# Gated rows scattered by token inside the expert stage, and the residual's bias added before the last stage

## The chip, the cores and the metric

The kernel runs on one core of a Trainium2 chip. The metric is the time of one execution on the device in microseconds (us), the median of several runs; less is better. A profile is one further execution, recorded by the hardware; times in it count from its first instruction. PE is TensorE, PEld its weight loads, DVE VectorE, ACT ScalarE, POOL GpSimd, SP SyncE; a q behind the name is the engine's sequencer, which issues DMAs.

## The reference

Eight images of 3x256x256 become grey images, their edge strengths `h` (256 rows of 256 per image), then one layer of attention and a mixture of experts. All in fp32:

```
h = edges(gray(x))                                   # 8 x 256 x 256
h = h + attention(layernorm(h))                      # 16 blocks of 16 rows per image, softmax inside a block
n = layernorm(h)
scores = softmax(n @ Wg.T); top two experts of 8 per token, weights w1, w2 = their scores / their sum
for e in range(8):
    a, b = split(n @ W1[e].T + b1[e])                # 256 -> 2 x 512
    out += comb[:, e] * ((a * sigmoid(b)) @ Wo.T + bo)   # 512 -> 256
h = h + out
```

There are 2048 tokens, so 4096 token-expert pairs.

## The kernel before

*Front (11 steps of a pipeline over 8 images).* Convolution, attention, both layer norms and the gate run for different images at the same time; TensorE's order is written out by hand, step by step. The sum `h` of an image (`h_all`, four buffers) is stored to the DRAM tensor `resid` by SyncE. The normalised rows `xn2` (256 numbers each) are scattered by GpSimd with indirect DMAs (`scatter`, L661) into `rows_in` in DRAM, once for each of the token's two experts, so that every expert's rows lie together; place numbers come from VectorE (`topk_places`, L891 to L894). In parallel the expert weights are loaded and split into a high and a low part (`w1_hi`, `w1_lo`), as every product is made of three fp32r passes.

*Drain and tables.* The last three steps only drain the pipeline. VectorE then makes tables (L964 to L1007): which expert each tile of 128 rows belongs to, where its rows start, where the gated rows of each token will lie (`gated_i`). SyncE and ScalarE fill the padding behind each expert's rows (`zero_behind`, L298) and load the first rows when all scatters have landed (`first_rows`, L316).

*Expert stage (39 tiles of 128 rows, as many as can be needed; here 36 hold rows and three are padding).* Per tile: SyncE loads the rows (`load_next`, L304) when the transposes of the tile two earlier are done; TensorE transposes them (L1239); ScalarE rounds the high part (L571); VectorE subtracts for the low part (`e_low`, L1015); TensorE makes 12 products of 512 columns (`e_product`, L1254); VectorE adds the bias to both halves (`e_gate`, L1023 and L1025); ScalarE takes the sigmoid (L578); VectorE multiplies (`e_out`, L1030, two buffers); SyncE stores the 256 KB to `rows_gated` (L403), in the order of tiles. During this stage GpSimd waits until the weights of the first experts are done with, and then loads all of `resid` into `res_in` (L696), which lies over them.

*Last stage (16 token tiles).* When the stores of the real tiles have landed (L703), GpSimd gathers for each token tile the rows of its first and its second expert with two indirect DMAs (L710) into `top1` and `top2`. These lie over the weights of the first seven experts. Then: ScalarE scales the first (`c_first`, L609), VectorE adds the scaled second (`c_sum`, L1057), TensorE transposes (L1278), ScalarE and VectorE split (`c_high` L604, `c_low` L1062), TensorE multiplies by `Wo` (12 products of 256 columns, L1286). VectorE adds `bo` times the sum of the weights to the residual (`c_bias`, L1068) and then the product (`c_result`, L1076); SyncE stores the result (L437). Four gathers of a kind are in flight at most (`NB`).

Of the kernel before, what the change touches and what calls it, by code (L numbers as in the profile page):

```python
# [30 lines left out]
P = 128  # L31
# [9 lines left out]
REGION = IMAGES * SIZE + P  # L41
MAX_TILES = (IMAGES * SIZE * TOP + EXPERTS * (P - 1)) // P
# [9 lines left out]
C_UP = C_HALO + 2  # L52
# [4 lines left out]
def shape_constants():  # L57
# [14 lines left out]
    c[9:18, C_HALO + 1] = 1.0  # L72
    return c


def build(nc, x, scharr, wqT, wkT, wvT, bq, bk, bv, wgT, w1T, b1, woT, bo, consts, zeros, out):
    ctx = ExitStack()
    with ctx:
        _build(nc, ctx, x, scharr, wqT, wkT, wvT, bq, bk, bv, wgT, w1T, b1, woT, bo, consts, zeros, out)


def _build(nc, ctx, x, scharr, wqT, wkT, wvT, bq, bk, bv, wgT, w1T, b1, woT, bo, consts, zeros, out):
# [14 lines left out]
    def sem(name):  # L97
# [3 lines left out]
    rows_in = nc.dram_tensor("rows_in", (ROWS, D), F32, kind="Internal").ap()  # L101
    rows_gated = nc.dram_tensor("rows_gated", (2 * MAX_TILES * P, H), F32, kind="Internal").ap()
# [10 lines left out]
    w1_hi, res_in, top1 = overlaid(  # L113
        EXPERTS * WE, [("w1_hi", EXPERTS * WE, F32R)], [("res_in", TILES * D, F32), ("top1", TILES * H, F32)])
    w1_lo, w1_raw_all, top2, result_all, weighed_all = overlaid(
        EXPERTS * WE, [("w1_lo", EXPERTS * WE, F32R)], [("w1_raw", EXPERTS * WE, F32)],
        [("top2", TILES * H, F32), ("result", NB * D, F32), ("weighed", NB * H, F32)])
    RES_EXPERTS = -(-TILES * D // WE)
    assert TILES * (H + D) <= LAST and TILES * H + NB * (H + D) <= LAST
    result = result_all[:, :].rearrange("p (b d) -> p b d", b=NB)  # L120
    weighed = weighed_all[:, :].rearrange("p (b h) -> p b h", b=NB)
    front_w, _ = overlaid(
        6 * 2 * P + 2 * 2 * KD * D, [("front_w", 6 * 2 * P + 2 * 2 * KD * D, F32R)],
        [("below", 2 * KH * D + 2 * H, F32R)])
    band = front_w[:, 0:12 * P].rearrange("p (g q o) -> p g q o", g=2, q=6)
    wqk = front_w[:, 12 * P:].rearrange("p (w g k e) -> p w g k e", w=2, g=2, k=KD)
    wo_h = front_w[:, 0:2 * KH * D].rearrange("p (g k e) -> p g k e", g=2, k=KH)
# [8 lines left out]
         ("bias_r", 2 * D + P, F32R), ("xn2_2", 2 * D, F32)])  # L136
# [13 lines left out]
    work = sb("work", [P, 5888])  # L150
    h_all = work[:, 0:2048].rearrange("p (b t w) -> p b t w", b=4, t=2)
    xn2 = [work[:, 2048:2560].rearrange("p (t w) -> p t w", t=2), work[:, 2560:3072].rearrange("p (t w) -> p t w", t=2),
           xn2_2[:, :].rearrange("p (t w) -> p t w", t=2)]
    xn2T = work[:, 3072:3584].rearrange("p (k n) -> p k n", k=KD)
# [122 lines left out]
    def live(u):  # L277
        return 0 <= u < IMAGES
# [27 lines left out]
    def first_rows(queue, j):  # L306
# [5 lines left out]
        for n in range(3):  # L312
            queue.wait_ge(res_stored[n], 16 * IMAGES // 4)
# [1015 lines left out]
```

## Time and profile before

| | us |
|---|---|
| median of 3 runs (lowest, highest) | 337.92 (337.91, 339.46) |
| the profiled execution: its own time | 339.71 |
| the profiled execution: span from first to last instruction | 337.9 |
| busy in the span: PE, DVE, POOL, ACT | 282.9, 229.6, 144.8, 136.1 |

The span is what the views of the profile show. A busy engine is not the bound by being busy; the chain of waits tells which wait ended last. Its shares: TensorE 66%, DMA 11%, DVE 6%, POOL 6%. The stages lie about so: front to 126 us, drain and tables to 170, expert stage to 290, last stage to the end.

### The profile page before, as it was taken

The numbers are of one execution on the slowest core, as the hardware profiler recorded it, in microseconds if no ns is written. First come the engines' busy times: TensorE is split into PE (matmuls) and PEld (weight loads), VectorE is DVE, ScalarE is ACT, GpSimd is POOL, SyncE is SP. The second block draws the span as 40 slices with busy tenths as digits, with TensorE's granted clock in tenths as the row PEclk, the third lists the DMA queues.
The fourth block names the chain that finished last, engine by engine and source line by source line (L and its number), as shares of the span: only waits on it lengthen the run. The fifth ranks groups of instructions, "written<-read, shape, count | busy, mean of one in ns | idle before, by whom it ended". The sixth has DMA issues, their size and how long they took to land.

```text
span 337.9 us, 6731 instructions
## 1 busy us (share of the span) xinstructions
PE 282.9 (84%) x1523; PEld 231.4 (68%) x1524; DVE 229.6 (68%) x632; ACT 136.1 (40%) x279; POOL 144.8 (43%) x216
## 2 busy tenths in 40 slices
PE   0457999999999998642089999999999999599786
PEld 0335778888788887531068887888888887397675
DVE  4953356667576467567327887788887879687785
ACT  1333466574663646542122233232333324354441
POOL 0008267497785677777800054000000002777760
PEclk9975899999999999965559999999999999879999
DMA  6485273372842554379614369433453432878882
GB/s 203 139 303 174 87 267 106 133 211 91 257 140 92 179 193 156 127 254 326 214 31 134 123 178 324 142 128 122 150 181 134 140 138 80 274 223 260 254 246 84
DMA packets 34182, 59.10 MB, mean 175 GB/s; under 512 B 5120, under 2 KB 22162, under 8 KB 33810
## 3 DMA queue, kind: packets, MB, share of 16 engines
q1 hardware_dynamic: 27792, 43.38, 38.3%
q0 software_dynamic: 4864, 14.69, 14.0%
q10 hardware_dynamic: 1506, 0.81, 0.9%
q8 instruction: 8, 0.13, 0.2%
q14 instruction: 12, 0.10, 0.1%
HBM read 40.09 MB, written 22.41 MB: 185 GB/s over the span
## 4 chain that ended last, share of the span: by engine, by line
PE 66%; DMA 11%; DVE 6%; POOL 6%; issue 5%; SPq 4%; ACT 1%; POOLq 0%; DVEq 0%; ACTq 0%
PE bank L1254 29%; PE both L1112 10%; PE bank L1121 7%; POOL top L710 5%; DMA top<-rows_gated,gated_i 5%; PE bank L1212 4%; PE both L1239 3%; DMA work<-rows_in 2%; PE bank L1140 2%; PE both L1115 2%; PE bank L1131 2%; SPq L366 2%; PE bank L1223 2%; PE bank L1174 1%; PE bank L1210 1%
## 5 line engine op out<-in xcount | busy, mean ns | idle before, releaser
L1254 PE MATMUL bank<-w_hi,xT 128*128 x312 | 107.5, 409 | 0.8 <-DVE xT L1015 0.8
L1254 PEld LDWEIGHTS bank<-w_hi,xT 128*128 128x128 f32 x312 | 59.9, 192 | 13.2 <-issue 1.4
L1254 PE MATMUL bank<-w_lo,xT 128*128 x156 | 62.1, 398 | 0.0
L578 ACT ACTIVATE work<-work 128x512 f32<-128x512 f32 x39 | 24.6, 632 | 82.5 <-DVE work L1023 82.5
L1112 PE MATMUL both<-gray_r,front_w 128*128 128x512 f32 x144 | 43.1, 451 | 15.0 <-DVE gray_r L770 15.0
L633 POOL TENSOR_TENSOR w_lo<-w_raw,w_hi 128x256 fp32r<-128x256 f32 x64 | 49.3, 801 | 0.0
L1112 PEld LDWEIGHTS both<-gray_r,front_w 128*128 128x128 f32 x144 | 29.4, 214 | 21.6 <-issue 13.0
L710 POOL DMA_INDIRECT top<-rows_gated,gated_i x32 | 32.3, 1009 | 9.6 <-issue 8.2
L1025 DVE TENSOR_TENSOR work<-bank,b_all 128x512 f32<-128x512 f32 x39 | 27.0, 691 | 12.8 <-PE bank L1254 11.4
L703 POOL TENSOR_TENSOR vare<-neg_half 128x2 f32<-128x2 f32 x2 | 0.8, 416 | 77.9 <-DMA rows_gated<-work 77.9
L1023 DVE TENSOR_TENSOR work<-bank,b_all 128x512 f32<-128x512 f32 x39 | 27.0, 692 | 10.2 <-issue 6.9
L1254 PEld LDWEIGHTS bank<-w_lo,xT 128*128 128x128 f32 x156 | 30.1, 193 | 5.2
L1030 DVE TENSOR_TENSOR work<-work 128x512 f32<-128x512 f32 x39 | 27.0, 692 | 3.7 <-DMA rows_gated<-work 0.5
L661 POOL DMA_INDIRECT rows_in<-work,place_i x24 | 23.8, 991 | 11.9 <-issue 6.0
L1239 PE MATMUL both<-cst,work 128*128 128x128 f32 x78 | 15.5, 284 | 13.2 <-DMA work<-rows_in 13.1
L1121 PE MATMUL bank<-xT,front_w 128*128 128x256 f32 x192 | 25.5, 290 | 0.0
L1121 PEld LDWEIGHTS bank<-xT,front_w 128*128 128x128 f32 x192 | 23.9, 191 | 0.7 <-issue 0.4
L1239 PEld LDWEIGHTS both<-cst,work 128*128 128x128 f32 x78 | 11.0, 145 | 18.8 <-issue 13.3
L644 POOL TENSOR_SCALAR vare<-mv 128x2 f32<-128x2 f32 x16 | 3.8, 240 | 43.2 <-DVE mv L814 42.8
L824 DVE TENSOR_REDUCE work<-both 128x256 f32<-128x512 f32 x16 | 10.3, 686 | 16.1 <-PE both L1115 16.1
L1015 DVE TENSOR_TENSOR xT<-both,xT 128x256 fp32r<-128x256 f32 x39 | 16.2, 418 | 6.6 <-ACT xT L571 6.6
L461 ACT ACTIVATE w_hi<-w_raw 128x1024 fp32r<-128x1024 f32 x16 | 16.5, 1056 | 5.9 <-DMA w_raw<-w1T 5.9
(158 smaller groups left out, 482.0 us busy)
## 6 DMA issues: line engine op xcount, KB each, us to landing
rows_gated<-work SPq DMA_DIRECT2D x39, 256.0 KB, 2.1
w_raw<-w1T SPq DMA_DIRECT2D x16, 512.0 KB, 4.0
shared<-x SPq DMA_DIRECT2D x8, 768.0 KB, 6.6
work<-rows_in SPq DMA_DIRECT2D x38, 128.0 KB, 2.0
b_all<-b SPq DMA_DIRECT2D x8, 512.0 KB, 6.4
resid<-work SPq DMA_DIRECT2D x8, 256.0 KB, 4.7
res_in<-resid POOLq DMA_DIRECT2D x16, 128.0 KB, 4.1
out<-result SPq DMA_DIRECT2D x16, 128.0 KB, 3.3
```

The costliest lines, as they stand in the source:

```text
L461: act.activation(w1_hi[:, c * 2 * H:(c + 1) * 2 * H], w1_raw(c), ACT.Copy).then_inc(S["w1_hi_made"], 1)
L578: act.activation(e_sig[:, p], e_b[:, p], ACT.Sigmoid).then_inc(S["e_sig_made"], 1)
L633: last = pool.tensor_tensor(w1_lo[:, cols], w1_raw_all[:, cols], w1_hi[:, cols].bitcast(F32), ALU.subtract)
L661: pool.indirect_dma_start(rows_in, bass.IndirectOffsetOnAxis(ap=place_i[:, 2 * u + t, k:k + 1], axis=0), xn2[u % NX][:, t, :], None).then_ ...
L710: pool.indirect_dma_start(rows[:, t * H:(t + 1) * H], None, rows_gated[0:MAX_TILES * P, :], bass.IndirectOffsetOnAxis(ap=gated_i[:, t, k:k ...
L1023: dve.tensor_tensor(e_b[:, p], ps_b[p][:, :], b1_all[:, ds(off + H, H)], ALU.add).then_inc(S["e_b_made"], 1)
L1025: dve.tensor_tensor(e_a[:, p], ps_a[p][:, :], b1_all[:, ds(off, H)], ALU.add).then_inc(S["e_a_read"], 1)
L1030: dve.tensor_tensor(e_out[:, p], e_a[:, p], e_sig[:, p], ALU.mult).then_inc(S["e_out_made"], 1)
L1112: pe.matmul(dst, band[:, g, 3 * k + dx, :], (gray_hi, gray_lo)[f][:, :, dx:dx + SIZE], start=(n == 0), stop=False)
L1121: last = pe.matmul(ps[:, m * SIZE:(m + 1) * SIZE], wqkv[w][:, g, k, m * P:(m + 1) * P], xT_f[:, f, k, :], start=(n == 0), stop=(n == 3 * K ...
L1239: last = pe.transpose(ps_et[p][:, k * P:(k + 1) * P], e_in[:, p, k * P:(k + 1) * P], ident)
L1254: last = pe.matmul(ps[:, :], xT_e[:, p, g, k, :], (w1_hi, w1_lo)[f][:, ds(off + k * 2 * H + col, H)], start=(n == 0), stop=(n == 3 * KD - 1))
```

## The change

Each row in `rows_in` becomes 258 numbers long: behind the 256 numbers VectorE writes the token's first expert, GpSimd twice the token's number. `xn2` and `e_in` grow alike, and padding rows are copied from an input `pads` instead of zeros; they carry an expert that no tile has and places of their own behind the real ones. The fills of `rows_gated` are gone.

In the expert stage VectorE works out, for each row, its target row (`e_row`: twice the token, plus one if the tile's expert isn't the token's first). GpSimd then stores each tile by an indirect DMA to `by_token`, where a token's two rows lie side by side. SyncE no longer stores there. The next rows may only be loaded when `e_row` has read the two extra columns. The sigmoid is now in place.

The residual is loaded into `res_in` in four DMAs on SyncE's queue, just after the row loads of tiles 2 and 3, with the load of `Wo` behind them; `res_in` has moved off the weights. For images 4 to 7, `add_bias` adds the bias on VectorE in the drain, before the residual's store; for images 0 to 3, `c_bias` is put into the expert stage, one per two tiles.

In the last stage SyncE loads each token tile's pairs, 4 KB per partition, with one DMA of 512 KB (`pair`), which lies over all the weights and so waits for the last product; GpSimd stores the results.

```diff
+ROW = D + 2
...
+    rows_in = nc.dram_tensor("rows_in", (ROWS, ROW), F32, kind="Internal").ap()
+    by_token = nc.dram_tensor("by_token", (TOP * (TILES + PADS) * P, H), F32, kind="Internal").ap()
...
+    res_in = work[:, 0:TILES * D]
...
+    e_out = work[:, 4096:4096 + 2 * H].rearrange("p (b h) -> p b h", b=2)
+    tile_e = work[:, 5128:5128 + MAX_TILES]
+    e_row = work[:, 5168:5168 + MAX_TILES].bitcast(I32)
...
-            sp.dma_start(rows_in[r:r + P, :], zero_rows).then_inc(S["regions_zeroed"], 16)
...
-            r = (LEAST_TILES + n) * P
-            sp.dma_start(rows_gated[r:r + P, :], zeros).then_inc(S["regions_zeroed"], 16)
+            sp.dma_start(rows_in[r:r + P, :], pads[(EXPERTS + n) * P:(EXPERTS + n + 1) * P, :]).then_inc(S["regions_zeroed"], 16)
...
-            if live(s - 3):
...
-                sp.wait_ge(S["h2_made"], 2 * (u + 1))
-                sp.dma_start(resid[u * SIZE:(u + 1) * SIZE, :].rearrange("(t p) w -> p t w", p=P),
-                             h_all[:, u % 4]).then_inc(res_stored[u % 4], 16)
+            if s - 3 in range(IMAGES - 4):
+                sp.wait_ge(S["h2_made"], 2 * (s - 2))
+                store_residual(s - 3)
...
+            if s >= IMAGES:
+                sp.wait_ge(S["res_made"], 2 * (s - IMAGES + 1))
+                store_residual(s - 4)
...
         first_rows(sp, 0)
-        def store_rows(j, p):
-            r = sp.value_load(tab_out[0:1, ds(j, 1)], min_val=0, max_val=(2 * MAX_TILES - 1) * P)
-            sp.wait_ge(S["e_out_made"], j + 1)
-            sp.dma_start(rows_gated[ds(r, P), :], e_out[:, p, :]).then_inc(e_stored[p], 16)
...
         def load_next(j, p):
             r = row_of(sp, j)
             sp.wait_ge(S["e_T"], j - 1)
+            sp.wait_ge(S["e_row_made"], j - 1)
             load_rows(sp, r, p)
...
-        for start, end in ((0, WO_AT), (WO_AT, LOOPED)):
-            with sp.Fori(start, end) as i:
-                for p in range(2):
-                    load_next(2 * i + p + AHEAD, p)
-                    store_rows(2 * i + p, p)
-            if start == 0:
...
+        sp.wait_ge(S["counts_made"], 1)
+        sp.wait_ge(S["res_made"], 8)
+        store_residual(IMAGES - 1)
+        for n in range(4):
+            sp.wait_ge(res_stored[n], 16 * IMAGES // 4)
+        for q in range(TILES // NB):
+            sp.dma_start(res_in[:, q * NB * D:(q + 1) * NB * D].rearrange("p (t d) -> p t d", t=NB),
+                         resid[q * NB * P:(q + 1) * NB * P, :].rearrange("(t p) d -> p t d", p=P)).then_inc(S["c_res"], 16)
+        sp.dma_start(wo_raw, woT.rearrange("(k p) e -> p k e", p=P)).then_inc(S["wo_in"], 16)
+        with sp.Fori(2, MAX_TILES // 2) as i:
+            for p in range(2):
+                load_next(2 * i + p, p)
+        load_next(MAX_TILES - 1, 0)
...
+        for p in range(2):
+            sp.wait_ge(e_stored[p], counts[p])
+        sp.wait_ge(S["e_a_done"], MAX_TILES)
+        for t in range(TILES):
+            if t >= NB:
+                sp.wait_ge(c_loaded[t % NB], 16 * (t // NB))
+            sp.dma_start(pair[:, t], by_token[TOP * t * P:TOP * (t + 1) * P, :].rearrange("(p k) h -> p k h", k=TOP))\
+              .then_inc(c_loaded[t % NB], 16)
...
-        act.wait_ge(res_stored[3], 16 * IMAGES // 4)
...
+            act.wait_ge(c_loaded[b], at16)
+            half = pair_all[:, ds(t * TOP * H, H)]
+            act.activation(half, half, ACT.Copy, scale=weight_of(t, 0)).then_inc(S["c_first"], 1)
...
         def scatter(u):
+            nonlocal steps
+            pool.wait_ge(S["xn2_made"], u + 1)
+            pool.tensor_copy(xn2[u % NX][:, :, D + 1], cst[:, C_TOKEN + 2 * u:C_TOKEN + 2 * u + 2]).then_inc(S["pool_step"], 1)
+            steps += 1
+            pool.wait_ge(S["pool_step"], steps)
             pool.wait_ge(S["places_made"], u + 1)
...
-        pool.wait_ge(S["e_a_done"], freed)
...
+        for j in range(MAX_TILES):
+            pool.wait_ge(S["e_row_made"], j + 1)
+            pool.wait_ge(S["e_out_made"], j + 1)
+            pool.indirect_dma_start(
+                by_token, bass.IndirectOffsetOnAxis(ap=e_row[:, j:j + 1], axis=0),
+                e_out[:, j % 2, :], None).then_inc(e_stored[j % 2], 16)
...
         for t in range(TILES):
-            pool.dma_start(res_in[:, t * D:(t + 1) * D], resid[t * P:(t + 1) * P, :]).then_inc(S["c_res"], 16)
...
-        for p in range(2):
-            pool.wait_ge(e_stored[p], counts[p])
...
-        for t in range(TILES):
-            if t >= NB:
-                for k in range(TOP):
-                    pool.wait_ge(c_loaded[k][t % NB], 16 * (t // NB))
-            for k, rows in enumerate((top1, top2)):
-                pool.indirect_dma_start(
-                    rows[:, t * H:(t + 1) * H], None, rows_gated[0:MAX_TILES * P, :],
-                    bass.IndirectOffsetOnAxis(ap=gated_i[:, t, k:k + 1], axis=0)).then_inc(c_loaded[k][t % NB], 16)
+            pool.wait_ge(S["c_out"], t + 1)
+            pool.dma_start(out[t * P:(t + 1) * P, :], result[:, t % NB, :]).then_inc(c_stored[t % NB], 16)
...
+            dve.wait_ge(S["xn2_made"], u + 1)
+            mark(dve.tensor_copy(xn2[u % NX][:, :, D], best_at[:, :, 0]))
...
+        def add_bias(u):
+
+            dve.wait_ge(S["wsum_made"], u + 1)
+            dve.wait_ge(S["small_in"], 64)
+            dve.wait_ge(S["xn2_made"], u + 1)
+            h = h_all[:, u % 4]
+            for t in range(2):
+                dve.scalar_tensor_tensor(h[:, t], bo_all[:, :], wsum[:, 2 * u + t:2 * u + t + 1], h[:, t], ALU.mult, ALU.add)\
+                   .then_inc(S["res_made"], 1)
...
+            if s == IMAGES:
+                add_bias(IMAGES - 4)
...
                     topk_places(s - 3)
+                    if s < STEPS - 1:
+                        add_bias(s - 3)
...
         dve.tensor_copy(pad_i[:, :], pad_f[:, :]).then_inc(S["pads_set"], 1)
+        add_bias(IMAGES - 1)
...
-        step(dve.tensor_scalar(start_of, expert_of, float(EXPERTS), float(MAX_TILES * P), ALU.is_ge, ALU.mult))
-        dve.scalar_tensor_tensor(tab_out[:, :], tile_no, float(P), start_of, ALU.mult, ALU.add).then_inc(S["out_rows_made"], 1)
...
-        step(dve.tensor_tensor(shifts, chosen_all[:, :, :, :].rearrange("p t k e -> p (t k) e"),
...
         def e_low(j, p):
             dve.wait_ge(S["e_hi"], j + 1)
+            at = ds(j, 1)
+            dve.scalar_tensor_tensor(e_row[:, at], e_in[:, p, D:D + 1], tile_e[:, at], e_in[:, p, D + 1:D + 2],
+                                     ALU.not_equal, ALU.add).then_inc(S["e_row_made"], 1)
             dve.tensor_tensor(xT_e[:, p, 1], ps_et[p][:, 0:KD * P].rearrange("p (k n) -> p k n", k=KD),
                               xT_e[:, p, 0].bitcast(F32), ALU.subtract).then_inc(S["e_split"], 1)
...
+        def c_bias(t):
...
+            row = res_in[:, ds(t * D, D)]
+            dve.scalar_tensor_tensor(row, bo_all[:, :], wsum[:, ds(t, 1)], row, ALU.mult, ALU.add).then_inc(S["c_biased"], 1)
...
+        FROM, LATER = 3, 2 * (IMAGES - 4)
+        for i in range(1, FROM):
+            two_tiles(i)
+        dve.wait_ge(S["wsum_made"], IMAGES)
+        dve.wait_ge(S["small_in"], 64)
+        dve.wait_ge(S["c_res"], 16 * TILES // NB)
+        with dve.Fori(FROM, FROM + LATER) as i:
+            two_tiles(i)
+            c_bias(i - FROM)
+        with dve.Fori(FROM + LATER, MAX_TILES // 2 - 1) as i:
...
         def c_sum(t, b, loaded):
-            dve.wait_ge(c_loaded[1][b], loaded)
+            dve.wait_ge(c_loaded[b], loaded)
             dve.wait_ge(S["c_first"], t + 1)
-            at = ds(t * H, H)
-            dve.scalar_tensor_tensor(weighed[:, b], top2[:, at], weight_of(t, 1), top1[:, at], ALU.mult, ALU.add)\
+            dve.scalar_tensor_tensor(weighed[:, b], pair_all[:, ds(t * TOP * H + H, H)], weight_of(t, 1),
+                                     pair_all[:, ds(t * TOP * H, H)], ALU.mult, ALU.add)\
...
-        dve.wait_ge(S["c_res"], 16 * TILES)
+        dve.wait_ge(S["c_biased"], LATER)
...
             c_low(t, t % 2)
-            c_bias(t)
```

## Rows read from the trace of the kernel before

**Rows 1.** Stages: us, busy us (count) PE, PEld, DVE, ACT, POOL; clock, DMA share, GB/s.
```profile
294.00:330.40 36.40, 32.02 (x226) 28.55 (x227) 28.66 (x55) 18.15 (x30) 25.75 (x26) 0.92 0.83 248
```

**Rows 2.** Chain of waits, last stage: start us, us, what.
```profile
283.19 2.04 DMA rows_gated<-work
...
325.97 4.45 DMA top<-rows_gated,gated_i
...
335.11 0.43 DVE result L1076
```

**Rows 3.** Order of time, GpSimd, last stage: start us, us, instruction, idle before.
```profile
285.63 1.03 POOL L710 DMA_INDIRECT top<-rows_gated,gated_i  x1
...
288.24 0.94 POOL L710 DMA_INDIRECT top<-rows_gated,gated_i  x1 [0.30 <-issue]
...
299.93 1.45 POOL L710 DMA_INDIRECT top<-rows_gated,gated_i  x1 [0.30 <-issue]
```

**Rows 4.** Order of time, TensorE, last stage.
```profile
290.00 0.39 PE L1254 MATMUL bank<-w_hi,xT 128*128 x1
...
299.71 1.68 PE L1286 MATMUL both<-front_w,xT 128*128 128x256 f32 x12
...
303.45 1.68 PE L1286 MATMUL both<-front_w,xT 128*128 128x256 f32 x12
...
333.38 1.64 PE L1286 MATMUL both<-front_w,xT 128*128 128x256 f32 x12
```

**Rows 5.** Chain of waits, expert stage.
```profile
170.93 5.48 PE bank L1254 x12
...
182.75 2.75 PE bank L1254 x12
...
200.59 2.75 PE bank L1254 x12
```

**Rows 6.** Groups by line and shape: busy us, mean ns, idle before and releaser.
```profile
L1025 DVE TENSOR_TENSOR work<-bank,b_all 128x512 f32<-128x512 f32 x39 | 27.0, 691 | 12.8 <-PE bank L1254 11.4
...
L1015 DVE TENSOR_TENSOR xT<-both,xT 128x256 fp32r<-128x256 f32 x39 | 16.2, 418 | 6.6 <-ACT xT L571 6.6
...
L1068 DVE SCALAR_TENSOR_TENSOR res_in<-bo_all,wsum,res_in 128x256 f32<-128x256 f32 x8 | 3.8, 477 | 0.0
...
L894 DVE SCALAR_TENSOR_TENSOR place_i<-best_f,place_f 128x4 int32<-128x4 f32 x8 | 1.6, 204 | 0.3
```

**Rows 7.** Order of time, VectorE, drain.
```profile
141.42 0.29 DVE L957 CUSTOM_DVE_ANT_0 work<-bank,cst 128x128 f32<-128x128 f32 x1 [0.46 <-PE bank L1223]
```

**Rows 8.** Order of time, GpSimd, drain.
```profile
160.94 0.98 POOL L661 DMA_INDIRECT rows_in<-work,place_i  x1 [0.30 <-issue]
```

**Rows 9.** SyncE's queue, who it waited for, 150 to 215 us: total, times, longest.
```profile
SPq L316 <- DMA rows_in<-work,place_i: 1.9, 1, 1.9
```

**Rows 10.** Order of time, TensorE, expert stage, two tiles around the residual loads.
```profile
203.32 0.48 PE L1254 MATMUL bank<-w_hi,xT 128*128 x1
...
210.04 0.49 PE L1254 MATMUL bank<-w_hi,xT 128*128 x1
```

**Rows 11.** Gathers of the last stage, from the tile's view.
```profile
DMA to landing us min/median/max: 3.6/4.3/5.8
```

**Rows 12.** DMA issues: engine, operation, count, KB each, median us to landing.
```profile
w_raw<-w1T SPq DMA_DIRECT2D x16, 512.0 KB, 4.0
...
res_in<-resid POOLq DMA_DIRECT2D x16, 128.0 KB, 4.1
```

**Rows 13.** Order of time, VectorE, last stage.
```profile
292.96 0.75 DVE L1057 SCALAR_TENSOR_TENSOR weighed<-top,weight 128x512 f32<-128x512 f32 x1 [1.02 <-DMA top<-rows_gated,gated_i]
...
299.82 0.74 DVE L1057 SCALAR_TENSOR_TENSOR weighed<-top,weight 128x512 f32<-128x512 f32 x1
...
330.44 0.75 DVE L1057 SCALAR_TENSOR_TENSOR weighed<-top,weight 128x512 f32<-128x512 f32 x1 [0.58 <-DMA top<-rows_gated,gated_i]
```

**Rows 14.** DMA rate in 40 slices of 0.2 us, 124 to 132 us.
```profile
GB/s 0 164 369 123 0 241 358 353 302 118 205 26 97 307 307 451 328 348 287 492 410 369 389 471 369 205 123 41 0 0 0 0 0 0 0 0 0 0 0 0
```

More of the change, by code:

```diff
@@ L157, in _build @@
-    v_sb = work[:, 4608:5120].rearrange("p (t w) -> p t w", t=2)
-    masked = work[:, 5120:5376].rearrange("p (t w) -> p t w", t=2)
-    probs = work[:, 5376:5632].rearrange("p (t w) -> p t w", t=2)
-    probsT = work[:, 5632:5888].rearrange("p (t w) -> p t w", t=2)
+    xn2 = [a.rearrange("p (t w) -> p t w", t=2) for a in (work[:, 2048:2048 + 2 * ROW], work[:, 2564:2564 + 2 * ROW], xn2_2[:, :])]
+    xn2T = work[:, 3080:3592].rearrange("p (k n) -> p k n", k=KD)
+    qT = work[:, 3592:4104].rearrange("p (k n) -> p k n", k=KD)
@@ L161, in _build @@
+    kT = work[:, 4104:4616].rearrange("p (k n) -> p k n", k=KD)
+    v_sb = work[:, 4616:5128].rearrange("p (t w) -> p t w", t=2)
+    masked, probs, probsT = (soft[:, n * 2 * P:(n + 1) * 2 * P].rearrange("p (t w) -> p t w", t=2) for n in range(3))
     band_raw = work[:, 2048:2048 + 6 * P].rearrange("p (q o) -> p q o", q=6)
     early = work[:, 2816:2816 + 3 * P]
-    stage_qkv = work[:, 3584:3584 + 3 * KD * D].rearrange("p (w k e) -> p w k e", w=3, k=KD)
-    htap = work[0:HALO, 5120:5144].rearrange("p (n f) -> p n f", f=6)
@@ L198, in _build @@
     srec = sb("srec", [P, 2])
-    logit = sb("logit", [P, 2, EXPERTS])
-    gexp = sb("gexp", [P, 2, EXPERTS])
+    logit, gexp = (soft[:, 824 + n * 16:840 + n * 16].rearrange("p (t e) -> p t e", t=2) for n in range(2))
     gsum = sb("gsum", [P, 2])
@@ L229, in _build @@
     tab_pad = sb("tab_pad", [1, 3], I32)
[L230 to L235 removed]
+    of_later = work[0:1, 5207:5210]
+    real_i, real_at = (work[0:1, 5210 + n * 2:5212 + n * 2].bitcast(I32) for n in range(2))
+    pad_f = work[0:1, 5214:5214 + EXPERTS]
+    pad_i = work[0:1, 5222:5222 + EXPERTS].bitcast(I32)
     both = ctx.enter_context(nc.psum_tensor("both", [P, 1024], F32))
@@ L266, in _build @@
     e_stored = [sem(f"e_stored{i}") for i in range(2)]
-    c_loaded = [[sem(f"c_loaded{k}_{i}") for i in range(NB)] for k in range(TOP)]
+    c_loaded = [sem(f"c_loaded{i}") for i in range(NB)]
     c_stored = [sem(f"c_stored{i}") for i in range(NB)]
@@ L310, in first_rows @@
         pads = queue.value_load(tab_pad[0:1, j:j + 1], min_val=1, max_val=16 * EXPERTS // 2 + 1)
-        queue.wait_ge(S["regions_zeroed"], 16 * 2 * (MAX_TILES - LEAST_TILES))
-        for n in range(3):
-            queue.wait_ge(res_stored[n], 16 * IMAGES // 4)
+        queue.wait_ge(S["regions_zeroed"], 16 * (MAX_TILES - LEAST_TILES))
         queue.wait_ge(padded[0], 16 * EXPERTS // 2)
@@ L466, in normalise @@
             for t in range(2):
-                last = act.activation(dst[:, t, :], rows[:, t, :], ACT.Identity, bias=shift_by[:, norm, t:t + 1],
+                last = act.activation(dst[:, t, 0:D], rows[:, t, :], ACT.Identity, bias=shift_by[:, norm, t:t + 1],
                                       scale=rstd[:, norm, t:t + 1])
```

184 lines of the change are left out of this document (67 added, 117 removed).

## The prediction

> **What bounds the kernel now.** I read the page first (TensorE busy for 84% of the span, its granted clock near full except between 150 and 170 us and at the end), then the chain of waits from its end backwards, then the order of time on each engine in the stretches where the chain leaves TensorE. Three stretches matter.
>
> The last stage comes first, because the chain goes through it on GpSimd. In its window TensorE is busy 32.0 of 36.4 us and the DMA engines 83% of the time [rows 1]. The reader is to see that the chain alternates between gather issues on GpSimd and gather landings [rows 2]: the first gather starts at 285.63, and the last of the 32 at 325.97 [rows 2, 3], so the spacing is 40.34 / 31 = 1.30 us, and a token tile, which needs two, gets its rows every 2.60 us. TensorE needs less: two tiles that did not wait took 303.45 - 299.71 = 3.74 us, 1.87 each [rows 4]. So this stage is paced by GpSimd and its landings, 0.73 us per tile above TensorE's own pace. There is a second thing in it: the last real tile's rows are stored at 283.19 [rows 2], and the gathers start right behind, while TensorE still multiplies padding tiles until 290.00 + 0.39 = 290.39 [rows 4]. The gathers overlap the padding tiles by 4.8 us.
>
> The expert stage before it is TensorE's: seven product groups on the chain stand (200.59 - 182.75) / 6 = 2.973 us apart, 2.75 of it the product itself [rows 5]. VectorE is close behind. Each of its three 128x512 operations takes 27.0 / 39 = 0.692 us per tile and the low-part subtraction 0.418, together 2.49 of 2.973; of the slack it spends 11.4 us waiting on the product [rows 6]. The product before those runs at half clock, 5.48 us [rows 5].
>
> The drain ahead of the expert stage is a chain of short steps over all engines.
>
> **The change, part by part.**
>
> *Front.* Seven fills of 256 KB go, and a two-column copy on GpSimd (about 0.2 us, by a VectorE operation on four columns, 0.204 [rows 6]) and one on VectorE come per image. TensorE sets this stretch and both engines wait in it; I cost it at nothing. Without the cover it is about 8 x 0.4 = 3.2 us.
>
> *Drain.* `add_bias` is two operations of 0.476 us [rows 6], about 0.9 as they overlap. Images 4 and 6 fall into waits of VectorE for the gate's exponentials and for TensorE. Image 5 stands ahead of the masked maximum, which now starts after only 0.46 us of idle [rows 7], so about 0.45 us goes onto the chain. Image 7 stands behind the pad table, while SyncE still waits for the scatters. The last scatter starts at 160.94 [rows 8], and SyncE's wait for the scatters [rows 9] is what releases the first row load; GpSimd's copy between the last two images' scatters puts another 0.3 on that, the extra VectorE copy about 0.1. Sum +0.9 us; bounds 0.3 (only the copy) and 1.6 (also 0.7 of the biases costed at nothing).
>
> *Residual and output weights.* Now the residual loads are 16 on GpSimd's queue, and around them two tiles took 210.04 - 203.32 = 6.72 us instead of 5.95 [rows 10], 0.77 lost. Then 2.1 MB of residual and 0.5 MB of weights leave on SyncE's queue ahead of the row load of tile 4, after a store of image 7's residual and its landing. By the last stage's 248 GB/s at 83% busy, 299 GB/s [rows 1], 2.6 MB take 8.8 us. Product 0 starts at 170.93 + 0.9 = 171.8; the residual store goes about 172.3, lands some 2.3 us later, the queue is empty again about 184.4 with a microsecond for the first bytes, and tile 4 lands about 185. TensorE wants it after products 0 to 2, at 171.8 + 5.5 + 0.4 + 2 x 2.97 = 183.6. Stall about 1.6, less the 0.77 that goes: +1.0 us. Bounds: -0.8 (no stall) and +4 (a rate of 220 GB/s). The row load itself now waits for `e_row_made`, up to 2 us later than for the transposes; it lands two tiles ahead, so 2 us of cover are left. Behind this wait SyncE has only the next row loads, for which TensorE's transposes wait. VectorE gets a wait for the residual ahead of its third pair of tiles, with all of its work behind it; by then, some 20 us into the stage, the 8.8 us of loads are over.
>
> *VectorE in the expert stage.* `e_row` is one column; between nothing and the 0.204 of the four-column one [rows 6] I take 0.16 us. Per tile 2.49 + 0.16 = 2.65 of 2.973; with a bias per two tiles 2.89. It fits, but the slack was 11.4 / 39 = 0.29 us per tile on average in waits [rows 6] and eight pairs ask for 0.80 against about 0.6. I take +0.5 us; bounds 0 and 8 x 0.4 = 3. The sigmoid in place and one wait less on ScalarE cost nothing, as ScalarE is idle for most of a tile.
>
> *Stores by GpSimd.* An indirect store may take 2 x 2.973 - 0.69 = 5.25 us from the end of `e_out` until VectorE needs the buffer. The gathers, 256 KB too, landed 3.6 to 5.8 us after issue, median 4.3 [rows 11], under heavy traffic; plus 0.3 us for GpSimd to get going. I take 4.6 and no cost, because the queue is light here; the upper bound is the second rival.
>
> *Last stage.* The gathers' 2.60 us per tile go. The pair buffer covers all the weights of the experts, so the loads wait for the last product, padding tiles included, and all sixteen stand behind that wait on SyncE; the 4.8 us of overlap are given back. They start at 290.39 + 0.9 + 1.0 + 0.5 = 292.8. A 512 KB load of the weights, with rows of 4 KB like the pairs, lands in 4.0 us [rows 12]: 296.8, with 0.1 for the wait 296.9. The scaling on ScalarE, as long as VectorE's 0.75 [rows 13], is now in front of every sum: 297.6. From the first sum to product 1 it took 299.71 - 292.96 = 6.75 us [rows 4, 13] at the low clock after the idle time, which is as long here: 304.4. Then 14 tiles at 1.87, 26.2: 330.6. From the start of product 15 to the end of its result 335.11 + 0.43 - 333.38 = 2.16 [rows 2, 4]: 332.7. The store took 337.9 - 335.54 = 2.4 from SyncE; from GpSimd I add 0.5, between nothing and the 1.7 by which its direct transfers of that size, 4.1 us [rows 12], lie above that: 335.6. The bias that leaves VectorE here frees 0.48 us per tile, worth nothing while TensorE paces. Loads and stores together move 640 KB per tile. At 299 GB/s that is 2.19 us; at 377 GB/s, the mean of the twelve slices from 307 to 369 in which two such weight loads ran [rows 14], 1.74. Rows of 4 KB are nearer to the second, so I let TensorE pace.
>
> What this row says of the first load the Trainium skill puts lower: "DMA: Bandwidth & Descriptors", in its section on the anatomy of one DMA, has about 2.0 us plus the bytes over 436 GB/s, an estimate of 3.2 us for 512 KB where the row has 4.0; by it the end would be 334.8.
>
> **Sum.** 337.9 + 0.9 + 1.0 + 0.5 up to the last product, and a last stage of 42.8 us instead of 47.5: 335.6, 2.3 us less. All on the profiled execution's span, 337.9; its own time was 339.71, the median of the runs 337.92. I put the difference on the median: 335.6 us.
>
> **The rivals.**
> 1. *The loads pace the last stage.* At 299 GB/s a tile comes every 2.19 us; tile 15 lands at 296.9 + 15 x 2.19 = 329.8. The scaling, then 333.38 - 330.44 = 2.94 to the product [rows 4, 13], 2.16 and 2.9: 338.5. For it speaks that 83% busy engines moved 248 GB/s [rows 1], against it that those were rows of 2 KB. Chance 0.17.
> 2. *The stores stall the expert stage* (slower). Beyond 4.95 us of landing each 0.1 us costs 37 / 2 x 0.1 = 1.9 us, as it returns every two tiles. At 5.8 [rows 11] it is 15.7 us: 351; at 5.2, 340. For it speaks the top of the gathers' range, against it their median and the light queue. Gather issues that began inside a sum took 1.45 us against 0.94 [rows 3, 13], so an issue can slip 0.5 us beside VectorE. The Trainium skill states this in "SBUF — State Buffer", section "SBUF: two separate sides": VectorE, reading two inputs from SBUF, and a GpSimd operation that reads SBUF hold a shared port for a whole instruction; the trace agrees with its 1.45 us, and by that rule a store behind which a bias runs would slip the same. With the slip alone the landing is 4.8, still under 4.95. Chance 0.14.
> 3. *VectorE paces the pairs with a bias*: +3 instead of +0.5, 338.1. Its waits on the product [rows 6] are all there is to give. Chance 0.09.
> 4. *No stall and a first load of 3.5 us*: 333.6. Chance 0.12.
>
> **How the numbers follow.** The forecast has 0.48 and its own range is 334 to 337.2. A measurement can tell about 0.5% here, 1.7 us: faster is below 336.2, slower above 339.6. Faster: 0.35 of the forecast's 0.48 and the fourth rival's 0.12, 0.47. Same: the other 0.13, 0.13 of the first rival and 0.07 of the third, 0.33. Slower: 0.14 of the second, 0.04 and 0.02 of the first and third, 0.20. The range 333 to 341.5 takes in all but the long half of the second rival.
>
> **What would show it.** First product near 171.8; one gap of 1 to 2 us on TensorE before product 3; product groups 2.97 us apart, without waits of VectorE's `e_out` for the stores; last product's end near 292.8; first pair landing 4 us later; then products 1.87 us apart without waits for loads. It is wrong if `e_out` waits for the stores, if the first row load comes more than 1.6 us late, or if ScalarE waits for pairs after the first four.

## The result and the profile after: 3.7% slower

| | before | after |
|---|---|---|
| median, us (runs) | 337.92 (4) | 350.59 (4) |
| lowest, highest | 337.45, 339.46 | 348.76, 352.39 |
| profiled execution: own time, span | 339.71, 337.9 | 352.39, 350.6 |

The ratio is 1.0367, 95% interval 1.0296 to 1.0437. The forecast was 335.6 with a range up to 341.5, so both the sign and the range missed. On the spans the change is +12.7 us where -2.3 was forecast. The work below splits the difference of 15.0 us by place. Medians here are over all runs of a kernel; ratios leave out runs more than 1.5% above the kernel's fastest, of which only experiment 8 and the second part of experiment 9 have any, two each.

**The start of the expert stage.** This is the chain of waits of the kernel after, from the first row load to the product of the fourth tile, tile 3 (start, length, what).

```profile
167.00 2.52 DMA e_in<-rows_in
169.66 0.67 PE both L1234 x2
...
172.86 2.38 DMA resid<-work
175.33 0.38 SPq L420
...
177.40 0.82 SPq L422
...
179.32 6.95 DMA e_in<-rows_in
186.31 0.69 PE both L1234 x2
187.00 5.13 PE bank L1249 x12
...
192.12 0.31 PE both L1234 x2
```

The first row load lands and the transposes start at 169.66, against 169.03 before. Then the chain goes over SyncE's queue: image 7's residual is stored, four quarter loads and the output weights are issued, and only at 179.32 the row load of tile 4, which takes 6.95 us. Two things follow. TensorE idles 4.00 us, as the order of time on it says (start, length, then in brackets the idle time before and who ended it):

```profile
181.91 0.40 PE L1249 MATMUL bank<-w_hi,xT 128*128 x1
186.31 0.69 PE L1234 MATMUL both<-cst,e_in 128*128 128x128 f32 x2 [4.00 <-DMA e_in<-rows_in]
```

And the product behind the idle time takes 5.13 us instead of 2.80. The windows view shows the reason (busy time of PE, PEld, DVE, ACT, POOL with counts, then the granted clock, DMA share and GB/s):

```profile
169.66:186.30 16.64, 11.71 (x44) 8.90 (x44) 7.99 (x17) 3.40 (x7) 1.94 (x2) 0.81 0.73 232
186.30:192.20 5.90, 5.89 (x17) 4.59 (x17) 1.25 (x3) 1.01 (x2) 0.96 (x1) 0.50 0.24 79
192.20:210.20 18.00, 18.00 (x84) 14.27 (x82) 14.66 (x31) 5.09 (x11) 4.80 (x5) 1.00 0.34 110
...
299.60:340.60 41.00, 33.82 (x256) 31.83 (x256) 29.34 (x50) 19.97 (x33) 9.60 (x17) 0.92 0.69 265
340.60:350.60 10.00, 0.00 (x0) 0.00 (x0) 0.03 (x1) 0.00 (x0) 0.54 (x1) 0.59 0.05 16
```

The granted clock is 0.50, the lower level (1.2 GHz), in the window that follows the idle time, and 1.00 in the next one.

The stall and the slow product can be read together: from the transposes at 179.13 to those at 195.07, three groups of transposes and product took 15.94 us, 6.9 more than three times the 3.02 us of an undisturbed group.

**The products.** Outside the pairs of tiles with a bias the transposes of successive tiles stand 3.02 us apart; before, the groups were 2.973 apart [rows 5]. In the pairs with a bias every second one comes later:

```profile
219.81 0.38 PE L1234 MATMUL both<-cst,e_in 128*128 128x128 f32 x2
222.82 0.38 PE L1234 MATMUL both<-cst,e_in 128*128 128x128 f32 x2
226.03 0.38 PE L1234 MATMUL both<-cst,e_in 128*128 128x128 f32 x2
...
266.01 0.38 PE L1234 MATMUL both<-cst,e_in 128*128 128x128 f32 x2
269.03 0.38 PE L1234 MATMUL both<-cst,e_in 128*128 128x128 f32 x2
```

**The last stage.** The first pair lands 4.60 us after its load starts, which is right behind the last product. From the first product of this stage on TensorE sets the pace (chain of waits):

```profile
298.88 0.71 PE bank L1249 x3
...
299.67 4.60 DMA pair<-by_token
304.29 0.73 ACT pair L603
...
305.14 0.76 DVE weighed L1062
...
312.05 1.41 PE both L1281 x12
313.47 0.44 PE bank L1273 x4
```

A tile takes 1.41 + 0.44 = 1.85 us (1.87 was forecast). From the last product's end to the last result's end it is 299.6 to 340.64, 41.0 us, against 45.15 before.

**The end.** The last result ends at 340.64. The next rows are the chain's last pieces, and then the instructions of the line that closes the program, by engine (length in ns three times, as there is one, and its start):

```profile
340.20 0.44 DVE result L1076
340.64 0.28 issue
340.92 0.54 POOL out L698
```

```profile
L92 DVEq DRAIN  x1: 464/464/464, 340.2 to 340.2; - x1
L92 POOLq COMPARE_BRANCH  x1: 38/38/38, 343.0 to 343.0; - x1
L92 POOLq DRAIN  x1: 7180/7180/7180, 343.2 to 343.2; - x1
```

The reader is to see that the chain ends at 341.5, while the span ends at 350.6. The window 340.6 to 350.6 above is empty on every engine but for one issue and the end of the last sum, and the DMA engines are 5% busy. What fills it is a drain of GpSimd's queue of 7.18 us: an instruction with which the program closes the queue, begun when the last store has landed. It is no counted work, so only the sequencer's rows show it. In the kernel before the same row reads:

```profile
L78 POOLq DRAIN  x1: 13192/13192/13192, 320.8 to 320.8; - x1
```

That drain ended at 334.0, ahead of the last result at 335.54, so it was hidden.

The balance on the spans, after less before: start +0.6; expert stage +8.3 from its first transposes to those of the last tile, and +0.3 from there to its last product; last stage up to its last result -4.1; from there to the end of the span 9.96 instead of 2.36, +7.6. Together +12.7.

### The profile page after: what moved, and what is told of

It is laid out like the page before. It is cut to its first block, busy times and chain, and to the rows that moved or that the text cites. A ratio compares the mean times of both kernels' runs of the same rounds, so it can differ in the third digit from the quotient of the medians.

```text
span 350.6 us, 6473 instructions
## 1 busy us (share of the span) xinstructions
PE 286.2 (82%) x1523; PEld 233.1 (67%) x1524; DVE 232.2 (66%) x671; ACT 136.2 (39%) x279; POOL 152.4 (43%) x228
## 4 chain that ended last, share of the span: by engine, by line
PE 74%; DMA 8%; DVE 6%; SPq 5%; issue 2%; ACT 2%; POOL 1%; DVEq 0%; ACTq 0%
PE bank L1249 30%; PE both L1107 9%; PE both L1281 7%; PE bank L1116 7%; PE bank L1207 4%; DMA e_in<-rows_in 3%; PE both L1234 3%; PE bank L1135 2%; PE bank L1273 2%; PE both L1110 2%; PE bank L1126 2%; SPq L369 2%; PE bank L1218 2%; DMA rows_in<-pads 1%; DMA pair<-by_token 1%
## 5 line engine op out<-in xcount | busy, mean ns | idle before, releaser
L1249 PE MATMUL bank<-w_hi,xT 128*128 x312 | 109.6, 415 | 1.1 <-DVE xT L1007 1.1
L691 POOL DMA_INDIRECT by_token<-work x39 | 37.7, 967 | 97.4 <-DVE work L1005 87.9
L572 ACT ACTIVATE e_b<-e_b 128x512 f32<-128x512 f32 x39 | 24.7, 633 | 86.2 <-DVE e_b L1015 86.2
L1015 DVE TENSOR_TENSOR e_b<-bank,b_all 128x512 f32<-128x512 f32 x39 | 26.9, 690 | 12.5 <-issue 7.2
L1017 DVE TENSOR_TENSOR e_a<-bank,b_all 128x512 f32<-128x512 f32 x39 | 26.8, 688 | 7.6 <-PE bank L1249 7.2
L1022 DVE TENSOR_TENSOR work<-e_a,e_b 128x512 f32<-128x512 f32 x39 | 27.0, 692 | 6.9 <-ACT e_b L572 2.6
L1234 PE MATMUL both<-cst,e_in 128*128 128x128 f32 x78 | 15.7, 287 | 18.2 <-DMA e_in<-rows_in 18.2
L660 POOL DMA_INDIRECT rows_in<-work,place_i x24 | 24.7, 1028 | 12.2 <-issue 5.5
L1234 PEld LDWEIGHTS both<-cst,e_in 128*128 128x128 f32 x78 | 10.8, 147 | 24.4 <-issue 15.8
L698 POOL DMA_DIRECT2D out<-result x16 | 8.7, 545 | 29.9 <-DVE result L1076 29.9
L567 ACT ACTIVATE xT<-both 128x256 fp32r<-128x256 f32 x39 | 14.4, 370 | 7.8 <-PE both L1234 7.7
```

Of the source, the lines that this page charges most:

```text
L572: act.activation(e_b[:, p], e_b[:, p], ACT.Sigmoid).then_inc(S["e_sig_made"], 1)
L660: pool.indirect_dma_start(rows_in, bass.IndirectOffsetOnAxis(ap=place_i[:, 2 * u + t, k:k + 1], axis=0), xn2[u % NX][:, t, :], None).then_ ...
L691: pool.indirect_dma_start(by_token, bass.IndirectOffsetOnAxis(ap=e_row[:, j:j + 1], axis=0), e_out[:, j % 2, :], None).then_inc(e_stored[j ...
L1015: dve.tensor_tensor(e_b[:, p], ps_b[p][:, :], b1_all[:, ds(off + H, H)], ALU.add).then_inc(S["e_b_made"], 1)
L1017: dve.tensor_tensor(e_a[:, p], ps_a[p][:, :], b1_all[:, ds(off, H)], ALU.add).then_inc(S["e_a_read"], 1)
L1022: dve.tensor_tensor(e_out[:, p], e_a[:, p], e_b[:, p], ALU.mult).then_inc(S["e_out_made"], 1)
```

## The experiments

Each is the changed kernel (or the kernel before, where it says so) with one edit. Ratios are to the kernel before on the same chip; the changed kernel's is 1.0367.

### 1. Result stores on SyncE

```diff
+        def store_result(t):
+            sp.wait_ge(S["c_out"], t + 1)
+            sp.dma_start(out[t * P:(t + 1) * P, :], result[:, t % NB, :]).then_inc(c_stored[t % NB], 16)
...
+            if t >= LAG:
+                store_result(t - LAG)
...
-            pool.dma_start(out[t * P:(t + 1) * P, :], result[:, t % NB, :]).then_inc(c_stored[t % NB], 16)
```

> The changed kernel with its sixteen result stores issued by SyncE again, interleaved with the pair loads; GpSimd ends with the expert stage. Theory: the 7.2 us at the end of the changed kernel are the drain of GpSimd's queue, which begins only behind that engine's last store. It then begins some 45 us earlier and is hidden, and the span ends about 2.5 us after the last result: 7 us less than the changed kernel, about 343. If the drain's length goes with the number of GpSimd's transfers (80 took 6.6 us behind the last gather, 87 took 7.2), the 71 that are left take about 5.9; if it is fixed, about 7. Rival: the last result itself or its landing ends late, and the drain only fills the time until then: no change, about 350.

342.55 us, ratio 1.0112 (1.0076 to 1.0148): 8.0 us less than the changed kernel by the medians, 8.6 by the ratios. The last result still ends late, at 339.54, but the span ends 2.3 us later. The closing rows of this run:

```profile
L92 POOLq DRAIN  x1: 9967/9967/9967, 300.8 to 300.8; - x1
...
L92 SPq DRAIN  x1: 13/13/13, 341.5 to 341.5; - x1
```

The drain of GpSimd's queue now lies under the last stage. The rival falls. The drain ends at 310.8, which is later than either length expected of it. It begins before the last store has landed, as the hidden drain of the kernel before does, so its length doesn't compare with that of the exposed ones; what sets it stays open. As it is hidden, it costs nothing.

### 2. The kernel before with its last four result stores on GpSimd

```diff
-        with sp.Fori(0, TILES // NB) as q:
+        with sp.Fori(0, TILES // NB - 1) as q:
             store_results(q)
...
+        for t in range(TILES - NB, TILES):
+            pool.wait_ge(S["c_out"], t + 1)
+            pool.dma_start(out[t * P:(t + 1) * P, :], result[:, t % NB, :]).then_inc(c_late, 16)
```

> The kernel before with its last four result stores issued by GpSimd. Theory: the drain of GpSimd's queue then begins behind the last store's landing and is exposed: about 340.5 + 7 us, 7 us more than the kernel before, some 345. If the drain's length goes with the time since the earlier transfers instead, which is the reason why the one of before ended 6.6 us behind the last gather, it is the same 6.6. Rival: only the issue of a store by GpSimd costs, 0.5 us or less: about 338.4.

344.27, ratio 1.0197 (1.0136 to 1.0258), 5.9 us more than the kernel before by the medians and 6.7 by the ratios, with nothing else of the change in it. In its profile the span ends 9.7 us behind the last result, against 2.36 in the kernel before. Its closing row has a drain of 6.94 us behind the last store:

```profile
L78 POOLq DRAIN  x1: 6940/6940/6940, 333.1 to 333.1; - x1
```

### 3. One store by GpSimd

As experiment 1, but the last of the sixteen stores goes through GpSimd:

```diff
+        pool.wait_ge(S["c_out"], TILES)
+        pool.dma_start(out[(TILES - 1) * P:TILES * P, :], result[:, (TILES - 1) % NB, :]).then_inc(c_late, 16)
+        pool.wait_ge(c_late, 16)
```

> As the run with the result stores on SyncE, but the last of the sixteen by GpSimd again: 72 transfers on GpSimd's queue instead of 87. Theory: the drain of GpSimd's queue lengthens with their number, 0.08 us each, since 84 took 6.94 us and 87 took 7.18: here 7.18 - 15 x 0.08 = 5.98 us, begun some 2.3 us behind the last store's issue, so that a single store by GpSimd costs nearly as much as sixteen. Rival: it depends on what lies shortly ahead of it (the stores of the last stage): with one store alone it is well under 5 us.

One run, 350.23, span 348.4 against 341.8 in experiment 1, 6.6 us more. The drain:

```profile
L92 POOLq DRAIN  x1: 5955/5955/5955, 342.2 to 342.2; - x1
```

5.955 us for 72 transfers, 6.940 for 84 (experiment 2), 7.180 for 87 (the changed kernel): 0.082 us each over the whole of GpSimd's transfers in the program, not only the late ones. So one store at the end costs nearly as much as sixteen.

### 4. Residual loads spread, four of 512 KB

```diff
-        with sp.Fori(2, MAX_TILES // 2) as i:
+        for i in range(2, 7):
             for p in range(2):
                 load_next(2 * i + p, p)
+            q = i - 2
+            if q < TILES // NB:
+                sp.dma_start(res_in[...], resid[...]).then_inc(S["c_res"], 16)
+            else:
+                sp.dma_start(wo_raw, ...).then_inc(S["wo_in"], 16)
...
-        FROM, LATER = 3, 2 * (IMAGES - 4)
+        FROM, LATER = 7, 2 * (IMAGES - 4)
```

> The changed kernel with the four residual loads and the load of the output weights spread over SyncE's queue, one behind each pair of row loads from tile 5 on; VectorE's biases begin four pairs later for it. Theory: the idle time ahead of product 3 and the half-clock product behind it come from the 2.6 MB that stand ahead of the row load of tile 4. Spread out, no row load is late: the idle time and the half-clock product go, 6.5 us less than the changed kernel, about 344. Rival: GpSimd's stores hold the stage there, whatever is loaded: the wait of the third product sum on its store stays, and the gain is under 2 us.

348.28, ratio 1.0311 (1.0254 to 1.0368): 2.3 us less than the changed kernel by the medians, 1.9 by the ratios, which is near the rival's number. The row loads are on time, the idle time and the half-clock product are gone, and the stage is 4.5 us shorter in the profile. But beside every quarter VectorE's product waited for GpSimd's store (line L1027 here; the next row is the longest of six such waits, 6.1 us together), and the tiles from 6 to 13 lost 3.1 us:

```profile
199.49 0.69 DVE L1027 TENSOR_TENSOR work<-e_a,e_b 128x512 f32<-128x512 f32 x1 [1.85 <-DMA by_token<-work]
```

### 5. Residual loads spread, sixteen of 128 KB

```diff
+        for i in range(2, 10):
+            for p in range(2):
+                load_next(2 * i + p, p)
+                t = 2 * (i - 2) + p
+                sp.dma_start(res_in[:, t * D:(t + 1) * D], resid[t * P:(t + 1) * P, :])\
+                  .then_inc(S["c_res" if t < 8 else "c_res_late"], 16)
+        sp.dma_start(wo_raw, ...).then_inc(S["wo_in"], 16)
...
+        FROM, LATER = 8, 2 * (IMAGES - 4)
```

> The changed kernel with sixteen residual loads of 128 KB, one behind each row load from tile 4 on, and the output weights behind them; VectorE's biases begin five pairs later. Theory: in the run with four loads of 512 KB, paced, the row loads were on time, but the stores of GpSimd landed late beside every quarter and VectorE waited for them, 3.1 us in all. Loads of a quarter of that size hold a store up by less: 1 us or less is left of it, and with the biases the expert stage is about 6.5 us shorter than the changed kernel's: 344. Rival: the bytes count and not the size of a load: as with the four, 348.

345.23, ratio 1.0265 (1.0209 to 1.0321), 5.4 us less than the changed kernel by the medians, 3.4 by the ratios. In its profile the stage from the first transposes to those of the last tile is 117.4 us instead of 123.5, 6.1 less where some 6.5 were expected. The transposes beside the loads now stand evenly:

```profile
180.28 0.38 PE L1238 MATMUL both<-cst,e_in 128*128 128x128 f32 x2
183.30 0.38 PE L1238 MATMUL both<-cst,e_in 128*128 128x128 f32 x2
186.32 0.38 PE L1238 MATMUL both<-cst,e_in 128*128 128x128 f32 x2
189.34 0.38 PE L1238 MATMUL both<-cst,e_in 128*128 128x128 f32 x2
```

So the residual's 2.1 MB are no trouble in pieces of 128 KB between the row loads, with the output weights behind them; all 2.6 MB at once ahead of a row load are. The late products of the pairs with a bias moved with the biases, from tiles 10 to 25 to tiles 20 to 33.

### 6. No biases in the expert stage

```diff
             two_tiles(i)
-            c_bias(i - FROM)
...
-        dve.wait_ge(S["c_biased"], LATER)
```

> The changed kernel without the eight bias operations in the expert stage: the bias of the first eight token tiles is left out. Theory: the 1.5 us by which the products of tiles 10 to 25 stand further apart than 3.02 us are VectorE's, which has no room for a bias in two tiles: without them all products from tile 6 on are 3.02 us apart and the stage is 1.5 us shorter. Rival: GpSimd's stores or the row loads do it: the gaps stay.

One run, 347.88. This kernel leaves out the bias of the first eight token tiles, so its result isn't the reference's; only its times are used. The second transposes of a pair are no longer late:

```profile
218.97 0.38 PE L1232 MATMUL both<-cst,e_in 128*128 128x128 f32 x2
221.99 0.38 PE L1232 MATMUL both<-cst,e_in 128*128 128x128 f32 x2
225.01 0.38 PE L1232 MATMUL both<-cst,e_in 128*128 128x128 f32 x2
228.03 0.38 PE L1232 MATMUL both<-cst,e_in 128*128 128x128 f32 x2
```

From tile 6 on all stand 3.00 to 3.02 us apart, 1.5 us less over the eight pairs. The rest of its gain lies at the start of the stage, where runs differ by a microsecond without a change there.

### 7. 32 bytes

```diff
-    work = sb("work", [P, 5232])
+    work = sb("work", [P, 5240])
```

> The changed kernel with 32 bytes more behind the work buffer and nothing else. In the changed kernel the buffer xT, from which TensorE loads its weights in the expert stage, begins at an address that is a multiple of 32 bytes and not of 64; in the kernel before it was a multiple of 128, and with the 32 bytes it is again. Theory: the 4 ns by which every one of the stage's matmuls became longer (0.2325 us apart instead of 0.2285) come from that. Products then stand 2.975 us apart again instead of 3.02, 1.7 us less over the stage. Rival: they come from GpSimd's stores, whose issues now run in this stage, or from the eight residual biases: the products stay 3.02 apart outside the pairs with a bias, and the time does not change.

The spacing came back, 2.97 to 3.00 us outside the biased pairs:

```profile
264.49 0.38 PE L1234 MATMUL both<-cst,e_in 128*128 128x128 f32 x2
267.49 0.38 PE L1234 MATMUL both<-cst,e_in 128*128 128x128 f32 x2
270.46 0.38 PE L1234 MATMUL both<-cst,e_in 128*128 128x128 f32 x2
273.45 0.38 PE L1234 MATMUL both<-cst,e_in 128*128 128x128 f32 x2
```

The time did not: 350.4, ratio 1.0386 (1.0330 to 1.0443). The edit moves every buffer behind `work`; of what the product reads only `xT`, TensorE's weights in this stage, lies there. In the profile the stage is 0.5 us shorter, not 1.7. In the biased pairs VectorE sets the pace, and they stayed 6.2 us long; and the stall before product 3 was 0.35 us longer in this run. The size expected of it was thus too large, as it took the address and VectorE as two costs that add.

### 8. The kernel before with 32 bytes more

```diff
-    work = sb("work", [P, 5888])
+    work = sb("work", [P, 5896])
```

> The kernel before with 32 bytes more behind its work buffer, so that xT begins at an address that is a multiple of 32 bytes and not of 64, as in the changed kernel. Theory: the address is the whole cause of the 4 ns: products 3.02 us apart instead of 2.975, 1.7 us more over the expert stage, about 338.7 where the kernel before has 337. Rival: the address matters only together with GpSimd's stores in the stage: 2.975 as before.

337.82, ratio 0.9985 (0.9945 to 1.0024): no time of 1.7 us appears. Its profile has the spacing of 3.01 to 3.02 us that the theory says:

```profile
263.09 0.38 PE L1239 MATMUL both<-cst,work 128*128 128x128 f32 x2
266.10 0.38 PE L1239 MATMUL both<-cst,work 128*128 128x128 f32 x2
```

That the address moves the spacing is shown by all profiles, from the median of each outside the pairs with a bias: 2.97 to 2.99 in the kernel before and experiments 2, 7 and 10, 3.01 to 3.02 in the changed kernel, this one and experiments 1, 3 to 6 and 9. That it moves the time by itself is not shown.

### 9. Fourteen pair loads early, and the wait that took their gain

```diff
-        sp.wait_ge(S["e_a_done"], MAX_TILES)
         for t in range(TILES):
+            if TOP * H * (t + 1) > LAST >= TOP * H * t:
+                sp.wait_ge(S["e_a_done"], MAX_TILES)
```

> The changed kernel in which only the pair loads of the last two token tiles, which land on the weights of the last expert, wait for the last product; the other fourteen go as soon as the last real tile is stored, while TensorE multiplies the padding tiles. Theory: the overlap of 4.8 us that the change gave back returns; the first pair no longer lands 4.6 us after the last product, so about 4 us less than the changed kernel, 346.5. Rival: the sixteen pairs come at their own pace, and the last two, which still wait, set the end: no gain, about 350.

350.82, ratio 1.0362 (1.0313 to 1.0412): no gain. The pairs did start early, at 292.88, 3.8 us ahead of the last product's end. The order of time on VectorE shows what happened:

```profile
296.85 0.69 DVE L1018 TENSOR_TENSOR e_a<-bank,b_all 128x512 f32<-128x512 f32 x1 [0.56 <-PE bank L1250]
301.75 0.69 DVE L1023 TENSOR_TENSOR work<-e_a,e_b 128x512 f32<-128x512 f32 x1 [4.21 <-DMA by_token<-work]
302.36 1.41 DVE L1063 SCALAR_TENSOR_TENSOR weighed<-pair,weight 128x512 f32<-128x512 f32 x2
```

The product of the last tile, which is padding, waited 4.21 us for a store that lay among the pair loads, and the first weighted sum stood behind it. So the rival's number came true, but not by the cause that it named. The follow-up writes the last two tiles' products in place:

```diff
-            dve.tensor_tensor(e_out[:, p], e_a[:, p], e_b[:, p], ALU.mult)
+            dve.tensor_tensor((e_a if last else e_out)[:, p], e_a[:, p], e_b[:, p], ALU.mult)
...
+            if j >= MAX_TILES - 2:
+                pool.wait_ge(e_stored[j % 2], 16 * (j // 2))
```

> As the run before with the fourteen early pair loads, but the last two tiles' products are written in place into the buffer of their first factor, so that VectorE waits for no store there; GpSimd waits in its place. Theory: that run gained nothing because VectorE's last product of a padding tile waited 4.2 us for a store that was slow among the pair loads, with the first weighted sum queued behind it. Without that wait the sum starts behind the last tile's first factor, about 298 instead of 302.4 on that run's scale, and the run is 4 us faster than it: 346.5. Rival: the pair loads need TensorE's own idle time anyway, and the first sum comes no earlier: 350.

346.10, ratio 1.0198 (1.0127 to 1.0269): by the ratios 5.5 us less than without this edit, and by the median of the three runs that the ratio uses, 344.58, 6.2. The first sum follows the last product of the stage, whose end is at 300.59 here, by 1.5 us, where it was 5.6 without the edit:

```profile
301.45 0.69 DVE L1025 TENSOR_TENSOR e_a<-e_a,e_b 128x512 f32<-128x512 f32 x1
302.06 0.74 DVE L1065 SCALAR_TENSOR_TENSOR weighed<-pair,weight 128x512 f32<-128x512 f32 x1
```

### 10. All repairs

Experiments 1, 5, 7 and both parts of 9 in one kernel.

> The four repairs together: result stores by SyncE, fine residual loads, fourteen early pair loads with the last two products in place, and the 32 bytes. Theory: the causes are separate and add up: 350.6 less 8 (drain of GpSimd's queue), 6 (loads ahead of a row load), 4 (early pairs) and 1.7 (address), about 331, which is 2% faster than the kernel before. Rival: the pairs are then paced by the loads that share SyncE and the DMA engines with the stores, or another wait takes the place of those removed: 336 or more.

333.10, ratio 0.9871 (0.9828 to 0.9915): 3.9 us or 1.3% faster than the kernel before, where 2% were expected, and 17.5 us less than the changed kernel. Its span is 331.8. Against the 350.6 of the changed kernel the expert stage up to the last tile's transposes is 7.0 us shorter, from the last product (292.9) to the last result (329.6) it is 36.7 instead of 41.0, and the end 2.2 instead of 9.96. On the spans that is 18.8 us of the 19.7 expected, by the medians 17.5, by the ratios 16.7. So the repairs very nearly add up.

## Why the prediction was wrong, by its own steps

- **The tail: "from GpSimd I add 0.5".** Wrong by 7.1 us, the largest miss. The step priced the store alone, between its issue and its landing, and the landing did come in 2.0 us. That GpSimd's queue is drained at the end, and that this begins behind the landing of its last store, for which GpSimd waits, was not in the sum. In the kernel before the same drain ended at 334.0, 6.6 us after GpSimd had issued its last gather, the one that starts at 325.97 [rows 2], and under the last products. Experiments 1, 2 and 3 show it from both sides: take the stores off GpSimd and 8.0 us go, put four on it in the kernel before and 5.9 come. The Trainium skill, "VectorE: DVE Perf Modes", section "The DRAIN you can't avoid", has drains of about 12 ns on all five engines, from what the runtime puts ahead of a program and behind it. The drain here stands in the program's own closing line: SyncE's, 13 ns in experiment 1, is as short as those, GpSimd's 7.18 us is not.
- **"Residual and output weights: +1.0".** Measured 6.9, less the 0.8 of the kernel before: 6.1. The mechanism, a row load behind 2.6 MB, was right; the size was not, for two reasons. The load of tile 4 landed at 186.27 where 185 was worked out, and TensorE wanted it at 182.3 and not at 183.6, because the group with the slow product 0 was shorter than before (6.47 us from transposes to transposes, against 7.18): 4.0 us of idle time instead of 1.6 (its own two times, 185 and 183.6, make 1.4). And the sum left out that the product behind an idle TensorE runs at the lower clock, another 2.3 us, though it drew on the very row, 5.48 us for product 0 [rows 5]. Experiment 5 takes the stall and the slow product away and gets 6.1 us in the stage.
- **"VectorE in the expert stage: +0.5".** Measured 1.5, shown by experiment 6. `e_row` took 0.21 us, not 0.16, and the eight pairs had no room for a bias: the third rival's mechanism at half its price.
- **A cost that no step had:** the products came 3.02 us apart, some 1.6 us over the stage, from an address that the new layout moved by 32 bytes against a multiple of 64 (experiments 7 and 8). That it can be won alone is not shown: experiment 7's time did not fall, nor did experiment 8's rise.
- **Last stage.** Forecast 39.9 us from the last product to the last result, measured 41.0. Pace and order were as said; the first pair took 4.6 us to land, not 4.0, and from the first sum to product 1 it was 6.9, not 6.75. The estimate of 3.2 for this load from the Trainium skill ("DMA: Bandwidth & Descriptors", the anatomy of one DMA), which the prediction set beside the row, is further off; that section's sum is for DMAs issued by GpSimd, and this one was SyncE's. The first rival (loads pace the stage) did not come about: ScalarE waited 5.0 us for the first two pairs together and VectorE once for 0.2, and after that no wait for a pair is left.
- **The stage called drain, ahead of the expert stage:** +0.6 where +0.9 stood.
- **The second rival** (stores stall the stage) had the sign but not the cause. GpSimd's stores landed in 2.9 us in the median, and VectorE waited for one only inside the burst of residual loads, 1.9 us. The slip of an issue beside VectorE, for which the Trainium skill's "SBUF — State Buffer", section "SBUF: two separate sides", was named, stayed small: 39 issues took 0.96 us in the median and 1.28 at most.

The two missed sizes, 7.1 and 5.1 us, make up 12.2 of the 15.0 us. The rest is 1.0 of VectorE, 1.6 of the address, 1.1 of the last stage and 0.3 behind the last transposes, less 0.9 for the shorter groups around product 0 and 0.3 of the stage called drain.

## What to carry to other kernels

Before work is moved onto GpSimd's queue near the end, look in the closing instructions for that queue's drain, and at what hides it: here one late transfer cost 6.6 us (experiment 3). A load burst is priced by the row load that stands behind it on the same queue, plus the half-clock product after the idle time; cut into pieces between the row loads (experiment 5), the residual left no gap in the products. And a transfer started earlier helps only if no wait for another transfer stands ahead of its consumer.

## What the runs showed of the hardware

- The closing drain of GpSimd's queue, begun after its last transfer had landed, took 5.955, 6.940 and 7.180 us for 72, 84 and 87 transfers issued by it in the whole program (experiments 3 and 2, the changed kernel), 0.082 us for each.
- With TensorE's weights read from an address 32 bytes off a multiple of 64, matmuls of 512 columns started 0.2325 us apart instead of 0.2285 (a product of twelve 2.80 us instead of 2.75) at the same granted clock of 1.00.
- Beside loads of 512 KB an indirect store of 256 KB landed up to 7.8 us after its issue in the changed kernel and 9.1 in the first part of experiment 9, against 2.9 in the median of both.
